# Two instruction streams of an expert stage, written out step by step or as loops

## What was changed

The streams of TensorE and ScalarE in stage 7 become loops of two steps, as those of VectorE and SyncE are. TensorE's loop has 10 turns, with one step ahead of it and one behind; ScalarE's has 11 turns. The order of the matmuls, transposes and activations is the same. TensorE's step no longer hands the registers of a quad's experts to the step after it: it loads the word of the present quad and that of the quad ahead, both at its start. Buffers, tiles, semaphores and their counts are the same; counts and offsets in the loops are now computed from the loop's register.

```diff
-            def step(q, now):
-
-                u = q % 2
-                ahead = experts_of(q + 1)
+            def step(q, u, turn, first=False):
+
+                now, ahead = experts_of(q), experts_of(q + 1)
                 hidden(q + 1, 1 - u, ahead)
-                turn_in(u, q // 2 + 1)
-                output(q, u, now, q == 0)
+                turn_in(u, turn)
+                output(q, u, now, first)
                 turn_hidden(q + 1, 1 - u)
-                return ahead
 
             pe.wait_ge(w7_loaded, 8 * 16)
             turn_in(0, 0)
             pe.wait_ge(shared_hid, 4 * (G - 1))
-            now = experts_of(0)
-            hidden(0, 0, now)
+            hidden(0, 0, experts_of(0))
             turn_in(1, 0)
             turn_hidden(0, 0)
             pe.wait_ge(shared_added, 2 * (G - 1))
-            for q in range(NQ - 2):
-                now = step(q, now)
-            ahead = experts_of(NQ - 1)
-            hidden(NQ - 1, 1, ahead)
-            output(NQ - 2, 0, now)
+            step(0, 0, 1, first=True)
+            with pe.Fori(0, NQ // 2 - 2) as j:
+                step(2 * j + 1, 1, j + 1)
+                step(2 * j + 2, 0, j + 2)
+            step(NQ - 3, 1, NQ // 2 - 1)
+            hidden(NQ - 1, 1, experts_of(NQ - 1))
+            output(NQ - 2, 0, experts_of(NQ - 2))
             turn_hidden(NQ - 1, 1)
-            output(NQ - 1, 1, ahead)
+            output(NQ - 1, 1, experts_of(NQ - 1))
 
         def quads_scalar(act):
...
-            for q in range(NQ - 2):
-                u = q % 2
-                tanh_gate(q + 1, 1 - u)
-                copy_in(q + 2, u)
-                copy_hidden(q + 1, 1 - u)
+            with act.Fori(0, NQ // 2 - 1) as j:
+                for u in range(2):
+                    tanh_gate(2 * j + u + 1, 1 - u)
+                    copy_in(2 * j + u + 2, u)
+                    copy_hidden(2 * j + u + 1, 1 - u)
```

## What the kernel has to compute

```python
logits = flat @ router_w.T + router_bias              # flat: 2048 x 256
topk_scores, topk_idx = top_k(softmax(logits), 4)     # then scaled to sum 1
h = silu(einsum('nd,ehd->neh', flat, gate_w)) * einsum('nd,ehd->neh', flat, up_w)   # E=32, H=128
expert_out = einsum('neh,edh->ned', h, down_w)
out = (take(expert_out, topk_idx) * topk_scores[:, :, None]).sum(axis=1)
out = out + silu(flat @ sgate_w.T) * (flat @ sup_w.T) @ sdown_w.T
```

## Where the time went without the edit

| what | value |
|---|---|
| median of 3 runs | 1683.66 us (1682.28 to 1686.09) |
| profiled execution, its time / its span | 1682.28 / 1680.5 us |
| TensorE (PE) busy over the span | 1372.9 us (82%) |
| stage 7 loop, 1480 to 1620 us: PE busy / VectorE / ScalarE / GpSimd | 139.54 / 77.28 / 45.13 / 79.44 us of 140 |
| the same stretch: granted TensorE clock | 1.00 |
| stage 5 loop, 1000 to 1170 us: PE busy | 170.00 us of 170, granted clock 1.00 |
| instruction DMA queues q8 and q14 over the span | 0.2% and 0.0% of the DMA engines |

### Its profile

The page is one execution under the profiler, slowest core; times in us unless marked ns, Lnnn a source line. Parts: engine busy times, 40 slices in busy tenths (PEclk is TensorE's granted clock), DMA queues, the critical chain, the costliest instruction groups (busy, mean ns, idle before and its releaser), DMA issues.

```text
span 1680.5 us, 18255 instructions
## 1 busy us (share of the span) xinstructions
PE 1372.9 (82%) x6041; PEld 769.9 (46%) x6042; DVE 756.1 (45%) x2011; ACT 437.4 (26%) x837; POOL 287.3 (17%) x300
## 2 busy tenths in 40 slices
PE   5999999999926799999998469999478651999993
PEld 3433334324413344444443447666345420588872
DVE  7372391383396335555653311211554610255546
ACT  2211121122123144344433023332122100133320
POOL 2100010010022000000000210000410076045560
PEclk9898999999967689999988589999665585999997
DMA  9700000000010000000000921110237023045436
GB/s 324 215 1 0 0 0 0 0 0 0 1 50 1 0 1 1 1 1 1 27 1 4 383 90 31 34 34 23 72 106 233 10 108 118 1 142 164 157 122 256
DMA packets 82960, 113.97 MB, mean 68 GB/s; under 512 B 7376, under 2 KB 71504, under 8 KB 82768
## 3 DMA queue, kind: packets, MB, share of 16 engines
q1 hardware_dynamic: 73680, 87.54, 16.2%
q0 software_dynamic: 9216, 25.57, 4.3%
HBM read 68.07 MB, written 45.02 MB: 67 GB/s over the span
## 4 chain that ended last, share of the span: by engine, by line
PE 72%; DVE 13%; another core or an unknown queue 4%; issue 4%; ACT 4%; DMA 2%; POOL 1%; SPq 1%; DVEq 0%; ACTq 0%; POOLq 0%
PE psum L1606 16%; PE psum L1031 5%; PE psum L1015 5%; PE psum L816 5%; PE psum L1774 5%; PE psum L717 3%; PE psum L1830 2%; PE psum L833 2%; DVE arena L2344 2%; PE psum L1807 2%; PE psum L1563 2%; PE psum L1854 2%; PE psum L573 2%; PE psum L1597 2%
## 5 line engine op out<-in xcount | busy, mean ns | idle before, releaser
L1606 PE MATMUL psum<-arena 128*128 128x512 f32 (+1 forms) x576 | 293.7, 638 | 0.3
L1606 PEld LDWEIGHTS psum<-arena 128*128 128x128 f32 (+1 forms) x576 | 96.6, 192 | 164.1 <-issue 161.3
L2344 DVE TENSOR_REDUCE arena<-psum 128x4 f32<-128x616 f32 x128 | 102.1, 798 | 128.5 <-PE psum L1774 127.2
L1774 PE MATMUL psum<-arena 32*128 32x308 f32 x512 | 113.5, 523 | 24.2 <-DVE arena L2344 22.9
L956 POOL DMA_INDIRECT ys<-xnT,arena x96 | 92.1, 959 | 127.0 <-DVE xnT L922 104.7
L1940 ACT ACTIVATE arena<-psum,arena 128x512 f32<-128x512 f32 x72 | 49.1, 686 | 234.1 <-PE psum L1606 223.5
L2054 ACT ACTIVATE arena<-psum 128x2048 f32<-128x2048 f32 x40 | 75.0, 1874 | 79.4 <-PE psum L1811 60.8
L816 PE MATMUL psum<-arena,xn 128*128 x384 | 89.1, 385 | 1.6 <-ACT xn L867 0.9
L1031 PE MATMUL psum<-arena,xn 128*128 x384 | 88.6, 385 | 2.0 <-ACT xn L1077 2.0
L1015 PE MATMUL psum<-arena,side 128*128 x192 | 88.4, 604 | 1.0 <-ACT side L1070 0.6
L717 PE MATMUL psum<-xnT,side 128*128 128x512 f32 x64 | 33.4, 682 | 65.6 <-DVE arena L765 58.1
(11 more groups left out here) (374 smaller groups left out, 2188.4 us busy)
## 6 DMA issues: line engine op xcount, KB each, us to landing
arena<-in_W SPq DMA_DIRECT2D x16, 1024.0 KB
xs<-zeros SPq DMA_DIRECT2D x1, 12864.0 KB, 53.3
xn<-xs SPq DMA_DIRECT2D x24, 536.0 KB
arena<-in_gate_up SPq DMA_DIRECT2D x4, 2048.0 KB, 15.2
arena<-ys SPq DMA_DIRECT2D x4, 2048.0 KB, 14.5
arena<-in_down SPq DMA_DIRECT2D x4, 1024.0 KB, 15.6
xs<-zeros SPq DMA_DIRECT2D x1, 3072.0 KB, 15.5
side<-xs SPq DMA_DIRECT2D x24, 128.0 KB
```

Of the source, the lines that this page charges most:

```text
L1606: ins = pe.matmul(bank[dict(hn=4, r=5, z=6, xn=7)[k]][:], lhs[:, cols], r, start=(start and n == 0), stop=(stop and n == len(w) - 1))
L1774: ins = pe.matmul(bank[4 + i][:, 0:2 * M].rearrange("p (h m) -> p h m", h=2), qhT[rows, n % 3, c, t * P:(t + 1) * P], keys[rows, l, c, b, ...
L2344: dve.tensor_reduce(neg[:, n % 2, t, 2 * pair:2 * pair + 2, 2 * c:2 * c + 2], psum[:, 4:6, 0:2 * M].rearrange("p b (h m) -> p b h m", h=2) ...
```

## Expected

TensorE's stream was taken to bound stage 7, with its sequencer's added work unhidden: 14.3 us for loads and indices plus 3 us for back edges, 1683.7 + 17 = 1701 us. Predicted was 1700 us, range 1691 to 1707.

## Measured

Slower: a run takes 1.2% more time than it did.

The changed kernel took 1706.2 us in the median of 6 runs (1696.8 to 1713.3), the kernel before 1684.2 us (1682.3 to 1695.5). The ratio is 1.0119, 95% interval 1.0089 to 1.0150: slower by 15 to 25 us. The profiled execution took 1705.23 us, its span is 1703.5 us, 23.0 us more than the span of before.

What follows compares the result with a forecast made beforehand.

Steps and rivals of the forecast that it cites:

- the path: Stage 7: TensorE is busy 139.5 of 140 us, so whatever its sequencer adds between VectorE's end and the next hidden layer lengthens the kernel.
- the main term: Stage 7, each of 22 steps: second word load plus index computation on TensorE's sequencer, 22 x 0.65 = 14.3 us.
- What bounds the stage, and where the second load falls: Stage 7: TensorE bounds; its sequencer starts the word load only at VectorE's end, with slack used up, so a second adds time.
- Price of the second load: TensorE's step in stage 7: 0.31 + 0.15 us plus gaps, about 0.6 us in each of 22 steps.
- Price of the loop: TensorE's loop in stage 7: 10 back edges of about 0.3 us, 3 us; indices some 0.05 us a step.
- Nothing gained by fewer instructions or by ScalarE's loop: Stage 7: nothing leaves the path; instruction fetches show no wait and ScalarE is busy a third of the stretch.
- The strongest rival: Stage 7 hides second load and branch as stage 5 does: about 1682 us, held unlikely; chances 0.06 faster, 0.08 within 0.2%.

## Review

### Why the forecast of 1700 us held, and what in it was off

The forecast was 1700 us in a range of 1691 to 1707. The median is 1706.2, 0.8 us inside the upper end, and three of the six runs lie above it: the path and the main term were right, the cost of the loop was forecast too low.

**Main cause.** TensorE's sequencer loads the present quad's word a second time, at a place where nothing hides it. In the steps of all six traces its next register instruction starts 0.01 to 0.10 us after VectorE has finished the hidden layer (0.24 in one), never before. Then it must issue four transposes, load the word of experts and issue the next hidden layer, while TensorE's matmuls last only some 1.0 us longer (1506.37 to 1507.33 us before). With the second load the way from VectorE's end to the next weight load grew from 1.06 us to 1.82 us (2.24 us at a back edge). The second load put alone into the kernel without loops lengthened the step from 6.75 to 7.46 us, 15.6 us over 22 steps. When, in the changed kernel, the same load was moved to just before the output, it ran under the matmuls of the hidden layer, and the undisturbed steps were shorter by 14 us over the loop; the whole kernel was not, as five other steps of that trace were longer, and it took 1.0066 (1.0030 to 1.0103) of the time before. The rest of the 23.3 us by which stage 7 grew is the loop on TensorE.

**What bounds the stage, and where the second load falls: right.** The prediction said that the first word load starts when VectorE ends and that a second one would stand in series behind it. It does; at a back edge the branch comes first. With ScalarE's loop alone, in a step in which VectorE ended 3.5 us behind the last weight load, the word load waited with it (1574.06 and 1574.1 us). The Trainium skill, in "Perfetto Trace Analysis", section "Per-engine timelines", draws a TensorE instruction that waits for its semaphore in a queue while the sequencer goes on to the next one. By that rule the word load could run ahead of the transposes' wait; this trace shows that it does not, and the measurement decides. Whether it is the transposes or the load itself that waits isn't shown.

**Price of the second load: nearly right.** It was set at 0.6 us, 13.2 us for 22; measured were 0.71 us by adding it and 0.64 us (half of 1.3) by moving it, 14 to 16 us.

**Price of the loop: the step that was mis-sized.** The prediction took 0.3 us for a back edge, 3 us in all, and 0.05 us a step for the indices, 1.1 us. With TensorE's loop alone the steps without a back edge take 7.59 us in the mean and those with one 8.09, so an edge costs 0.50 us, some 5 us for ten turns; and 7.59 against the 7.46 us of two loads without a loop leaves 0.13 us in each of 22 steps, 2.9 us. That this is the indices and the computed counts of the waits is argued from the records: two more register instructions, of 51 and 42 ns, stand on the way to the hidden layer (lines 801 and 813, up to 1520.4 us). Together it is 8 us where 4 were forecast. With the load moved 0.9 us a pair of steps stayed, 0.1 more than the loop's own 0.50 + 2 x 0.13, so the hidden load itself cost at most 0.1 us. The prediction added up the durations of the records, 0.07 + 0.21 us and an addition (0.03 us), but between VectorE's end at 1510.83 and the next word load at 1511.4 more than half a microsecond goes by. The Trainium skill, "Perfetto Trace Analysis", section "Per-engine timelines", says of a sequencer-only instruction that the profile reports only its execution, not the wait for a semaphore ahead of it and not the propagation of its own behind it. The trace agrees that time lies between the records: those of one word load add up to 0.31 + 0.15 + 0.02 us, while in the changed kernel two loads start 0.7 to 0.8 us apart. What fills these gaps isn't shown.

**Sum.** 15.6 + 5 + 2.9 = 23.5 us by the steps, against 23.3 us in the two traces and 17 forecast. The terms are differences between steps of single traces. The timed runs, at 1.19% (0.89 to 1.50), are 20 us; they are too coarse to confirm the share of the loop: the second load alone measured 1.0131 (1.0097 to 1.0165), and TensorE's loop with both loads 1.0104 (1.0065 to 1.0143).

**Nothing gained by fewer instructions or by ScalarE's loop: right, with an open end.** ScalarE's loop alone gave a ratio of 1.0004 (0.9967 to 1.0040). The rows name ScalarE's copy of the inputs as the releaser of the hidden layer in the changed kernel, and it does come late there; but with TensorE's loop alone it is on time and the steps are just as long, so it is no cause. ScalarE's loop may still cost something now and then, which the prediction did not consider. In two of the three traces with that loop (with it alone, and with the load moved) a tanh began 3.4 to 3.7 us late two times in each, always behind its back edge; in the third, that of the changed kernel, and in the three traces without it, none did (0.03 to 0.05 us). So these late starts have no part in the 23.3 us.

**The strongest rival, that stage 7 hides the load as stage 5 does: wrong, but not for the reason given.** The prediction set it aside because in stage 7 the wait on VectorE lies directly ahead of the loads. In stage 5, where TensorE is busy all the time, it lies there too, as the trace of before shows: VectorE ends at 1055.82, the branch follows at 1056.0 and the two word loads at 1056.4 and 1057.2, just as in stage 7. Timeline of all engines, before, 1055 to 1061 us, and below it the sequencer's rows, lines 1055 and 1036:

```profile
1054.59 1.23 DVE L1096 COPY xn<-psum 128x1024 f32<-128x1024 f32 x1 [3.77 <-PE psum L1015]
...
1058.07 1.04 PE L1024 MATMUL psum<-ident,xn 128*128 128x128 f32 x8
```

```profile
L1055 PEldq COMPARE_BRANCH  x1: 207/207/207, 1056.0 to 1056.0; - x1
L1036 PEldq TENSOR_LOAD <-expert x2: 299/301/303, 1056.4 to 1057.2; - x2
```

What differs is the work that TensorE still has at that moment: its matmuls last until 1059.11, 3.3 us from VectorE's end, against 1.0 us in stage 7. The moved load points the same way: under the hidden layer's matmuls stage 7 hides it as well.

### What to carry to other kernels

Ahead of a register load, a branch or an address computation on a busy engine, ask where its sequencer stands in time: behind a wait that ends just before the engine runs dry, each costs its full length, and the same instruction at another place, under long matmuls, costs little or nothing. Price it from the start of one to the start of the next, not by the sum of its records. When a written-out stream becomes a loop, look at what the registers carried from step to step: a value loaded again may cost more than the loop.

### What the runs showed of the hardware

- One load of a word from SBUF into a TensorE register, with the operations that belong to it, took 0.7 to 0.8 us of its sequencer from start to start; the load itself 295 to 554 ns in the changed kernel, 304 in the median.
- A word load behind transposes that wait for VectorE did not start before VectorE had ended, even where the weight loader had been idle for 3.5 us (1574.06 and 1574.1 us).
- A back edge of TensorE's loop cost 0.50 us. Its branch was 208 ns (76 in the last turn), while that of ScalarE's loop was 40 to 45 ns (line 881, eleven turns).
- The releaser that the profile names for a wait can be a bystander: ScalarE's copy was named for 13.4 us in the changed kernel, and it cost nothing.
- A stop of TensorE can be followed by a lower clock. In the trace with ScalarE's loop alone, after the second idle time of 3.1 us the granted clock was 0.66 in the mean from 1630 to 1640 us, and 16 matmuls of a hidden layer took 6.19 instead of 3.72 us; after the first, as long, it stayed at 1.00, the higher of the two levels (2.4 GHz; the lower is 1.2 GHz).
